# Identity products in TensorE's last three iterations, and a last layer norm normalised by ScalarE alone

## The edit

While `soft` has no unit left (`st_["soft"].off` of 32, 33 and 34), TensorE multiplies the 128 x 128 identity by itself, as many times as the table `WARM` says for that iteration and step, at the head of the step. It does so 20 times more behind the pipeline and 10 times when the tile table is written. The product goes to a PSUM bank that nothing reads then. In the last layer norm ScalarE normalises all four rows of a group, VectorE none; the statistics have a place of their own for each of the 8 groups, in the space of the expert weights' buffer, and the wait that guarded the two places of before is gone.

```diff
-        fst = sb("fst", [P, 2, LAST, 6], F32)
...
+        rest = [arenaf[:, 0:GROUPS * LAST * 6], arenaf[:, 1024:1024 + GROUPS * LAST * 2]]
+        fst, fmv = (t.rearrange("p (g a w) -> p g a w", g=GROUPS, a=LAST) for t in rest)
...
+        WARM = [{2: 6, 3: 3, 6: 3, 7: 3, 10: 4, 11: 3, 14: 3}, {2: 10, 3: 4, 4: 2, 6: 3, 10: 5, 11: 2, 14: 3}, {3: 12, 8: 2, 11: 6}]
...
             for g in range(GROUPS):
-                sp.wait_ge(s_ly, g + 1)
                 sp.wait_ge(s_la, g + 1)
...
+            def turn_over(times):
+
+                for _ in range(times):
+                    nc.tensor.matmul(pm[:, 0, 0:P], identf[:], identf[:], start=True, stop=True)
+
             def side(k, st_):
...
+                if st_["soft"].off >= UNITS:
+                    if st_["soft"].off == UNITS and k == 0:
+                        pe.wait_ge(s_red, 8 * UNITS)
+                    turn_over(WARM[st_["soft"].off - UNITS].get(k, 0))
...
             run(iteration)
 
+            turn_over(20)
             pe.wait_ge(s_w2, 16 * NE)
             pe.wait_ge(s_tab, 1)
+            turn_over(10)
...
                 act.wait_ge(s_nb, g + 1)
-                for u in range(LAST // 2, LAST):
+                for u in range(LAST):
                     last = act.activation(fout[:, g * LAST + u, :], tot[:, g * LAST + u, :], ACT.Identity,
...
-                    if g >= 2:
-                        dve.wait_ge(s_la, g - 1)
...
-                    for u in range(LAST // 2):
-                        last = dve.tensor_scalar(fout[:, g * LAST + u, :], tot[:, g * LAST + u, :], fmv[:, i, u, 0:1], frs[:, i, u:u + 1],
-                                                 ALU.subtract, ALU.mult)
-                    last.then_inc(s_ly, 1)
```

More of the change, by code:

```diff
@@ L234, in build_decoder @@
         fout = arena1[:, GROUPS * LAST * E:2 * GROUPS * LAST * E].rearrange("p (a e) -> p a e", e=E)
-        fst = sb("fst", [P, 2, LAST, 6], F32)
[L236 to L239, removed]
+        rest = [arenaf[:, 0:GROUPS * LAST * 6], arenaf[:, 1024:1024 + GROUPS * LAST * 2]]
+        fst, fmv = (t.rearrange("p (g a w) -> p g a w", g=GROUPS, a=LAST) for t in rest)
+        fve, frs, fnb = (arenaf[:, 2048 + 512 * n:2048 + 512 * n + GROUPS * LAST].rearrange("p (g a) -> p g a", g=GROUPS) for n in range(3))
         pm = ps("pm", [P, 2, S], F32)
@@ L348, in build_decoder @@
         s_lr = sem("last_rstd")
-        s_ly = sem("first_half_normalised")
-        s_la = sem("second_half_normalised")
+        s_la = sem("rows_normalised")
         s_out = sem("output_stored")
@@ L640, in _ @@
                 pool.wait_ge(s_ln, 3 * g + 3)
-                pool.tensor_tensor(frs[:, g % 2, :], fve[:, g % 2, :], half[:].to_broadcast([P, LAST]), ALU.pow).then_inc(s_lr, 1)
+                pool.tensor_tensor(frs[:, g, :], fve[:, g, :], half[:].to_broadcast([P, LAST]), ALU.pow).then_inc(s_lr, 1)
         @block.tensor
@@ L995, in _ @@
                 act.wait_ge(s_nb, g + 1)
-                for u in range(LAST // 2, LAST):
+                for u in range(LAST):
                     last = act.activation(fout[:, g * LAST + u, :], tot[:, g * LAST + u, :], ACT.Identity,
-                                          bias=fnb[:, g % 2, u:u + 1], scale=frs[:, g % 2, u:u + 1])
+                                          bias=fnb[:, g, u:u + 1], scale=frs[:, g, u:u + 1])
                 last.then_inc(s_la, 1)
@@ L1250, in _ @@
                 if g < GROUPS:
-                    i = g % 2
+                    i = g
                     dve.wait_ge(s_rl[g], 16)
-                    if g >= 2:
-                        dve.wait_ge(s_la, g - 1)
                     for u in range(LAST):
@@ L1264, in _ @@
                 if g > 0:
-                    g, i = g - 1, (g - 1) % 2
+                    g = i = g - 1
                     dve.wait_ge(s_lr, g + 1)
```

## What the kernel has to compute

```python
x = _layernorm(x + attn(x, ...))          # 16 heads; output projection, residual and a layer norm inside
x = _layernorm(x + xattn(x, ctx, phi))    # Q, K, V; softmax(Q K^T / 16 + phi terms) V
x = _layernorm(x + ffn(x))                # router, top 2 of 8 experts, gelu of 1024, weighted sum

def _layernorm(x, axis=-1, eps=1e-05):
    m = jnp.mean(x, axis=axis, keepdims=True)
    v = jnp.var(x, axis=axis, keepdims=True)
    return (x - m) / jnp.sqrt(v + eps)
```

## Baseline

| what | value |
|---|---|
| median of 3 runs | 1443.72 us (1441.68 to 1443.93) |
| the profiled execution | 1446.84 us, its span 1445.0 us |
| TensorE (PE) busy | 1304.2 us, 90% of the span |
| VectorE (DVE) busy | 829.4 us, 57% |
| ScalarE (ACT) busy | 680.2 us, 47% |
| GpSimd (POOL) busy | 420.7 us, 29% |
| chain that ended last | PE 82%, DVE 10%, issue 3%, DMA 2% |

### One profiled run, no edit

How to read it: one execution, slowest core, us unless ns; L and a number is a source line. 1 busy time by engine, 2 the same in 40 slices (tenths; PEclk the granted TensorE clock), 3 DMA queues, 4 the chain that set the end, 5 groups by cost and what they waited for, 6 DMA issues and landing times.

```text
span 1445.0 us, 29247 instructions
## 1 busy us (share of the span) xinstructions
PE 1304.2 (90%) x8862; PEld 907.2 (63%) x8863; DVE 829.4 (57%) x2277; ACT 680.2 (47%) x1451; POOL 420.7 (29%) x560
## 2 busy tenths in 40 slices
PE   4789999999999999999998965999999999999990
PEld 1334555555545555555554444999999999999980
DVE  2567887878787878787877334333333333333325
ACT  0056666666666666666666532333333333333322
POOL 3012233333333232323233123222222222222222
PEclk7599999999999999999999876999999999999995
DMA  5233323232323232323223443222222222222216
GB/s 141 83 102 138 102 69 107 74 103 78 98 83 101 80 100 81 99 82 99 82 91 115 157 197 91 46 37 36 36 36 36 36 36 36 36 36 36 36 19 236
DMA packets 93310, 119.05 MB, mean 82 GB/s; under 512 B 29760, under 2 KB 68928, under 8 KB 91040
## 3 DMA queue, kind: packets, MB, share of 16 engines
q1 hardware_dynamic: 79440, 98.79, 21.8%
q0 software_dynamic: 13776, 19.09, 7.8%
HBM read 59.62 MB, written 31.93 MB: 63 GB/s over the span
## 4 chain that ended last, share of the span: by engine, by line
PE 82%; DVE 10%; issue 3%; DMA 2%; ACT 1%; SPq 1%; POOL 0%; POOLq 0%; ACTq 0%; DVEq 0%
PE p_pv L856 17%; PE p_pm L790 11%; PE p_pm L843 9%; PE p_pe L843 9%; PE p_pv L815 8%; PE p_pz L663 5%; PE p_pz L717 4%; PE p_pz L753 4%; DVE b_nmx L1167 4%; PE p_pz L695 3%; PE p_pz L745 2%; PE p_pz L730 2%; PE p_pz L703 2%; DVE b_arena L1056 1%; PE p_pz L710 1%
## 5 line engine op out<-in xcount | busy, mean ns | idle before, releaser
L968 ACT ACTIVATE b_arena<-p_pe 128x1024 f32<-128x1024 f32 x256 | 262.3, 1024 | 208.8 <-PE p_pe L795 205.0
L1167 DVE TENSOR_REDUCE b_nmx<-p_pm 128x2 f32<-128x1024 f32 x256 | 311.8, 1218 | 75.7 <-PE p_pm L790 74.2
L856 PE MATMUL p_pv<-b_arena,b_kx 128*128 x1136 | 256.8, 379 | 0.0
L634 POOL DMA_INDIRECT sums<-b_vx,b_kept x71 | 143.5, 2022 | 356.8 <-DVE b_vx L1239 317.7
L856 PEld LDWEIGHTS p_pv<-b_arena,b_kx 128*128 128x128 f32 x1136 | 210.5, 190 | 25.7
L790 PE MATMUL p_pm<-b_halves 32*128 32x512 f32 x1024 | 194.9, 456 | 31.6 <-DVE b_nmx L1167 19.2
L1239 DVE SCALAR_TENSOR_TENSOR b_vx<-p_pv,b_kept,b_bw 128x256 f32<-128x256 f32 x71 | 34.3, 484 | 305.5 <-PE p_pv L856 227.1
L795 PE MATMUL p_pe<-b_halves 32*128 32x512 f32 x1024 | 190.6, 448 | 4.0 <-ACT b_arena L968 4.0
L986 ACT ACTIVATE b_kx<-p_pm,b_b 128x128 f32<-128x128 f32 x288 | 82.3, 369 | 173.5 <-PE p_pm L843 173.4
L790 PEld LDWEIGHTS p_pm<-b_halves 32*128 32x128 f32 x1024 | 80.3, 189 | 130.8 <-DVE b_nmx L1167 79.4
L986 ACT ACTIVATE b_kx<-p_pe,b_b 128x128 f32<-128x128 f32 x280 | 80.0, 369 | 169.6 <-PE p_pe L843 169.6
(11 more groups left out here) (156 smaller groups left out, 1734.6 us busy)
## 6 DMA issues: line engine op xcount, KB each, us to landing
b_halves<-b_arena SPq DMA_DIRECT2D x128, 128.0 KB
b_arena<-in_w SPq DMA_DIRECT2D x16, 1024.0 KB, 6.2
b_xg<-sorted_x SPq DMA_DIRECT2D x71, 129.0 KB, 2.1
b_halves<-b_arena SPq DMA_DIRECT2D x32, 256.0 KB
b_phi<-in_phi SPq DMA_DIRECT2D x32, 256.0 KB, 2.9
values<-b_arena SPq DMA_DIRECT2D x32, 136.0 KB, 1.7
b_arena<-values SPq DMA_DIRECT2D x128, 34.0 KB, 2.1
b_arena<-in_xt SPq DMA_DIRECT2D x32, 128.0 KB, 2.3
```

The lines of the kernel that those rows point to most:

```text
L634: pool.indirect_dma_start(sums, bass.IndirectOffsetOnAxis(ap=kept[:, t.r, 1:2].bitcast(U32), axis=0), yo[:, t.r % 2, :], None, bounds_chec ...
L856: last = nc.tensor.matmul(pv[:, o.r % 2, 0:E], hidden[o.r % 2][:, c * P:c * P + P], arena2[:, bass.ds(expert * (FC * E) + c * E, E)], star ...
L968: act.activation(prob[:, c0:c0 + 2 * S], pe_[:, :, :].rearrange("p a s -> p (a s)"), ACT.Exp, scale=0.25).then_inc(s_exp, 1)
L1167: dve.tensor_reduce(nmx[:, peak.r % 2, c0:c0 + NJ + 1:NJ], pm[:, :, :], AX.X, ALU.max, negate=True).then_inc(s_red, 1)
```

## Measured

Faster: a run takes 0.75% less time than it did.

The kernel after took 1433.33 us in the median of 6 runs (1426.39 to 1433.67), the kernel before 1442.93 us (1440.8 to 1443.93). The medians lie 9.6 us apart. The ratio of the two kernels is 0.9925, with a 95% interval of 0.9904 to 0.9945: by it the kernel is 10.8 us faster, between 7.9 and 13.9. The profiled execution after took 1433.67 us, its span 1431.9 us.

The account below looks back on a forecast made before the run. Bounds: a chain across four engines with TensorE mostly at 1.2 GHz while draining, then a last layer norm paced by VectorE. Gains of 6 and 4.7 us, together 10.7, gave 1433.0 us, range 1428.5 to 1438.0.

Parts of the forecast that it names:

- last layer norm: End of the path: ScalarE takes all four rows, about 2.2 us a group, and becomes the limit; 4.7 us less.
- first draining iteration: First of the three last pipeline iterations, without score matmuls left: the chain loses 0.6 us if the products hold the clock.
- attention scores, second draining iteration: Four score matmuls that took 3.77 us at a low clock, 2.10 at a high one: about 1.7 us less.
- projection of the queries ahead of them: Cross attention's query projection in the draining pipeline: 1.0 us less, half of its 2.09 us.
- values behind them, the turns and the router: Draining pipeline, behind the scores: 2 us less on the values and 1 on turns and router.
- first expert tile: First 32 hidden matmuls of the experts, 5.21 us against 3.73 later: 1.5 us less if the clock holds.
- off for identity products ahead of real work, and for a clock that falls again: Deduction of 1.8 us from 7.8: fillers ahead of real work, clock falling while the first tile is fetched; leaves 6 us.
- The mechanism of the front: Draining iterations to first expert tile: identity products in TensorE's gaps hold its clock, shortening its chain steps; 6 us net.

## Review

### Why the prediction was right, and which of its terms were not

The main cause of the measured gain of 10.8 us (ratio 0.9925, 0.9904 to 0.9945) is twofold. The identity products keep TensorE at 2.4 GHz while the pipeline drains (its last three iterations, in which only the last stages have work), and its short steps on the chain take about half the time: with the products alone the stretch from the projection of the first draining iteration to the second expert tile, the front, was 50.03 us, against 55.4 to 57.05 us in four kernels without them, and the kernel took 0.9952 of the time before (0.9934 to 0.9971). And the last layer norm is no longer a loop between VectorE and ScalarE: ScalarE's normalising, from its first row to its last, takes 16.0 us instead of 22.34, and with that alone the kernel took 0.9964 (0.9947 to 0.9981).

The prediction had 6 us for the first part and 4.7 for the second, 10.7 in all, and 1433.0 us; 1433.33 us was measured. That it came so close is in good part luck. It started from a median of 1443.72 us for the kernel before, which six runs put at 1442.93. And in the two profiles its terms add up to 12.8 us, 2.1 more than forecast, of which the layer norm has 1.63 and the first draining iteration 0.43:

| term | forecast us | in the traces us |
|---|---|---|
| attention scores, second draining iteration | 1.7 | 3.77 to 1.97: 1.80 |
| projection of the queries ahead of them | 1.0 | 2.09 to 1.17: 0.92 |
| values behind them, the turns and the router | 3 | 2.43 |
| first draining iteration | 0.6 | 1.03 |
| first expert tile | 1.5 | 0.35 |
| off for identity products ahead of real work, and for a clock that falls again | -1.8 | not apart: within the rows above |
| last layer norm | 4.7 | 6.33 |
| sum | 10.7 | 12.8 |

The first draining iteration is counted from its projection to its reduction of the scores (5.19 us before, 4.16 after). The values and what follows are counted from that reduction in the second iteration to the division of the values (7.53 and 5.52 us), and on to the end of the last router (5.07 and 4.65 us). Between these steps 0.05 us is lost again.

**The mechanism of the front held.** The granted clock was 1.00 from 828 to 880 us, where it had been 0.50 for most of 852 to 892 us; before it fell, TensorE had been busy 1.19 of the 4 us from 848 to 852 us, and with the products it was busy all 4. TensorE's eight records of the second iteration's values took half as long, by the timelines before (L753) and after (L759):

```profile
865.36 3.75 PE L753 MATMUL p_pz<-b_vx,b_arenaf 128*128 128x256 f32 x8 [0.74 <-ACT b_arenaf L957]
```
```profile
861.47 1.89 PE L759 MATMUL p_pz<-b_vx,b_arenaf 128*128 128x256 f32 x8
```

The steps of the other engines on the chain kept their lengths: VectorE's reduction of the scores takes 0.69 us in both. The Trainium skill, "TensorE: Matmul & The Clock Gate", Part 1, section "What's actually happening", says that "the default state is throttled, and activity releases the throttle". This trace agrees: 0.50 in the stretches with gaps, 1.00 in the same stretches filled. The busy share alone does not tell the two apart: from 856 to 868 us before, TensorE was busy 2.69 to 3.25 of each 4 us at 0.50, and from 872 to 880 us after, 2.47 to 2.58 at 1.00.

**The first expert tile was mis-sized**: 1.5 us forecast, 0.35 seen. The prediction itself named the reason, a clock that falls again while the tile is fetched, and took it off in a lump of 1.8 us, together with identity products that stand ahead of real work. The tile's missing 1.15 us and some 0.4 us of products in the way (below) make about 1.5 us of that lump, so the two errors nearly cancel. The first 32 records of hidden matmuls took 5.21 us before, 4.87 with all 104 products, and 5.35 us when the last 30 were left out; at full clock they take 3.57 on the chain. By these single profiles the last 30 products bring some 0.5 us, and the rest of the front's gain comes from the 74 inside the iterations.

**The identity products stand mostly where TensorE waited before.** The chain after lists 28 records of them, 3.28 us. The 16 ahead of the last counting of rows by expert take 1.89 us while VectorE chooses the experts; the counting starts 0.05 us behind that choice, as it did before. The six ahead of the first iteration's scores take 0.67 us; with them that iteration took 4.16 us, against 4.10 us in two kernels that have no products and were at full clock there. The six ahead of the second iteration's values do stand in the way: the values start 0.46 us behind ScalarE's copy of their operand, and before 0.14 us. So these two places cost 0.06 and 0.32 us, some 0.4 together.

**What the first draining iteration gains depends on the execution.** The prediction put 0.6 us on it and the two profiles show 1.03; in that of before the clock was down in this iteration, 0.82 and 0.75 from 836 to 844 us. In two of the four profiles without products it was at 1.00 and the iteration as short as with them; in the other two it took 5.19 and 5.32 us. In all three profiles with products it took 4.16 us, so how much they give there differs from one execution to the next.

**The last layer norm was mis-sized too**: 4.7 us forecast, 6.33 seen. ScalarE was taken at 2.2 us for four rows, twice the 1.09 us that two took. But 1.09 us for two rows of 0.59 us each already says that they overlap and that a further row adds 0.50; four took 2.07 us where ScalarE had a group to itself, and 32 without a pause 16.01 us. So ScalarE did not become the limit alone, as the prediction had it: VectorE, too, starts a group every 2.0 us, and seven such steps with the 2.07 us of the last group make the 16.0.

**The layer norm's two halves do not simply add.** With eight places and no wait, but with the rows still shared between VectorE and ScalarE, the rows took 18.33 us, 4.0 less than before. With ScalarE alone, but two places and the wait, they took 29.89 us, 7.5 more than before, and the kernel was slower: 1454.16 us in one run. In the kernel before, VectorE could begin the statistics of a group only when ScalarE had finished the rows of an earlier one, as its timeline shows (L997 are ScalarE's rows, L1256 the statistics):

```profile
1422.82 1.09 ACT L997 ACTIVATE b_arena<-b_arena,b_fnb,b_frs 128x256 f32<-128x256 f32 x2 [2.22 <-DVE b_fnb L1267]
1424.01 1.41 DVE L1256 BATCH_NORM_STATS2 b_fst<-b_arena 128x6 f32<-128x256 f32 x4 [0.58 <-ACT b_arena L997]
```

So whatever is added to ScalarE is added to the loop; with a place for each group the two run side by side.

**Why the median shows less than the traces.** The two traces differ by 12.8 us at the places that were changed; the ratio gives 10.8, with an interval that holds 12.8. Two things of the executions bear on it. They differ by several microseconds before the change acts, which widens that interval. And the front of a kernel without the products took 55.4 to 57.05 us in four profiles, so that the same 50.08 us after is a gain of 5.4 to 7.0 us, depending on the profile it is set against. Whether the rest is more than this scatter is not settled.

### What to carry to other kernels

Where a pipeline drains and short matmuls alternate with other engines on the chain, look at the granted clock of those stretches: products whose result nobody reads, put where TensorE waits anyway, shorten its real steps if the clock is down there; behind the last real step they brought some 0.5 us here. Before work is moved from one engine to another, look for a wait that ties the two to each other through a shared buffer: here moving the rows alone cost 7.5 us, a place per group alone gained 4.0, and both together 6.3. When a change is smaller than the scatter of executions, compare stretches between the same two instructions in the traces, not spans.

### What was not expected of the hardware

What an execution does ahead of the change decides up to 7.65 us of the span, and most of that at its start. Seven profiles, of kernels that run the same work up to there, reach the projection of the first draining iteration between 832.24 us (the new layer norm alone) and 839.89 us (ScalarE's rows with two places). VectorE's first division of attention values in them comes between 132.4 and 138.4 us, which is 6.0 us of it. From there to the 28th division, near 785 us, all seven take 650.4 us; the rest comes between there and the projection, a stretch in which the clock falls for some microseconds between 810 and 825 us. The expert stage behind scatters by 0.5 us only, 523.69 to 524.20. The difference at the start goes with the clock of the first iterations: in the first 100 us the mean granted clock was 0.71 in the execution that came last there, 0.74 in those of before and after, and 0.80 or 0.81 in the four that came first. One stretch of it, in the kernel before:

```profile
20.00:40.00 20.00, 12.38 (x32) 6.16 (x32) 6.91 (x10) 1.29 (x3) 1.29 (x1) 0.50 0.27 87
```

and in the kernel with the new layer norm alone:

```profile
20.00:40.00 20.00, 10.76 (x40) 5.04 (x40) 8.38 (x10) 1.29 (x3) 1.29 (x1) 0.67 0.30 94
```

The same stretch stands at 0.50 in one execution and at 0.67 in the other, and holds 40 records of TensorE instead of 32. No run changes this clock alone, so that it is the cause is likely and not shown. The Trainium skill's page "TensorE: Matmul & The Clock Gate", section "What's actually happening", says that the number of slow matmuls at a kernel's start differs from run to run; the profiles here agree in so far as the clock of this stretch was 0.50 in three of them and 0.67 in four.
